# A causal attention inside a one-core megakernel gets a schedule table of its own; VectorE's other work is spread over its short units

## The chip, the cores and the metric

The kernel runs on one core of one Trainium2 chip. The metric is the device time of one execution in microseconds (us). Engine names: PE is TensorE (matmul), DVE is VectorE, ACT is ScalarE, POOL is GpSimd, and SP is SyncE, which here only issues DMAs. "L689" is line 689 of the kernel before; the change adds lines, so the same instruction has a slightly higher number in the changed kernel (L689 becomes L698, L1423 becomes L1436, L865 becomes L873).

## What is computed

Eight sequences of 512 tokens, width 128, pass through four blocks, each inside `x = x + layernorm(block(layernorm(x)))`:

```python
x = L0_attn_x                                             # (8, 512, 128)
x = x + _layernorm(_L0_attn_ref(_layernorm(x, axis=-1), ...))   # 16 heads, no mask
x = x + _layernorm(_L0_ffn_ref(_layernorm(x, axis=-1), ...))    # 8 experts, top 2
x = x + _layernorm(_L1_attn_ref(_layernorm(x, axis=-1), ...))   # 16 heads, 4 kv groups, causal, rope
x = x + _layernorm(_L1_ffn_ref(_layernorm(x, axis=-1), ...))    # token shift, squared relu, sigmoid gate
```

The third is where most of the change lies:

```python
Xr = rope(X); Q = Xr @ W_q.T; K = Xr @ W_k.T; V = Xr @ W_v.T     # 16 q heads, 4 kv heads of width 8
scores = einsum('bghsd,bgtd->bghst', Q, K) / sqrt(8) + triu(-1e9)
out = einsum('bghst,bgtd->bghsd', softmax(scores), V) @ W_o.T
```

## The kernel before, in words

The program has four stretches: first attention, experts (`moe_*`, 23 tiles of 512 gathered tokens), second (causal) attention, and the last block (`mix_*`). In the causal attention a **block** b is one sequence, and a **step** b has 16 **units** u = 0..15 (4 head groups g times 4 tiles t of 128 tokens). Every engine walks through the same steps and units in a fixed program order (`run_steps`), and semaphores tie them together.

In step b, unit u, PE makes two kinds of scores. `score_t` gives the scores of block b with keys on the partitions; ACT takes their exponential and `values` multiplies them with V. `score` gives the scores of 8 units later (`score_unit`: from u = 8 on these are of block b+1), of which DVE takes the row maxima (`maximum`, L689, two instructions a unit). Because of the causal mask the tile t is 512, 384, 256 or 128 wide, so units 0, 4, 8, 12 are wide and units 3, 7, 11, 15 narrow. A **quarter** below is four units, from one wide unit to the next.

All other matmuls of the step go through one PSUM bank, `PM`, one item at a time: the table `MISC` (line 65) says at which unit. PE computes an item at the end of its unit (an item at u-0.5 goes in the middle of unit u); ACT or DVE empties the bank in the next unit, and PE's next item waits until it is empty (`pe.wait_ge(S["misc_free"], n - 1)`), with all scores behind it in PE's order. The items are: `xT` (transpose of the normalised input of block b+2), `q`, `k`, `v` (projections), `m0`..`m3` (the maxima of a head group, transposed; DVE copies them to `MT`, L747, and SP's `load_max`, L865, moves them into the operand rows, and `score_t` of that group waits for it), `oT0`..`oT3` (a group's output, transposed; DVE divides it with L724 and L727, `RL` and `XO`), `xoT` and `out` (output projection).

Around a step: DVE takes the statistics of block b+2 in unit 0 and 1 (`project`), POOL normalises and rotates it (`normalise_input`, `rotate`, result `XR`) and splits q and k into three bf16 terms (`split`, L396 to L399, four chained operations each). SP writes the terms to DRAM (`to_scratch`, L835) and reads them back as operands (`load_half`, L859 and L860). For block b+3 POOL fetches the two expert outputs of each token (`fetch`, L1416, eight indirect DMAs), and DVE weighs, adds, normalises and adds them to X (`weigh` L1423, `combine` L1429, statistics, `add` with L277 and L1441). POOL normalises and adds the output of block b-1 (`add_output`).

The step before step 0, `OPENING_STEP` (b = -1), has only scores and projections; the table `OPENING` sets its items, in both attentions. The step before that, b = -2, is done beside the last expert tiles (`beside`). The first attention has the same steps and the same code, with tables `MISC` and `OPENING`, no mask and all tiles 512 wide.

## Time and profile before

| what | us |
|---|---|
| median of 3 runs | 1156.0 (1154.29 to 1157.29) |
| profiled execution, its own time | 1156.58 |
| its span in the trace | 1154.8 |
| busy in the span: PE / DVE / ACT / POOL | 966.6 / 881.9 / 697.0 / 579.6 |
| first attention, its opening included | 28.8 to about 460 |
| last expert matmuls end, causal attention starts | about 680 |
| causal attention, steps 0 to 8 | 714 to about 1100 |

The profiled execution is 0.6 us from the median. Times below are us from the start of the span. Where a row ends in [1.46 <-DVE XO L727], the engine sat idle for 1.46 us just before that instruction, and what released it was DVE's instruction at L727 that writes XO. In the rows of stretches the columns are the stretch, its length, and busy us of PE, PEld (weight loads), DVE, ACT and POOL with the number of instructions in brackets (in rows 7 PE's alone); then PEclk, the DMA engines' busy share and GB/s. PEclk is the TensorE clock granted, 1.00 being 2.4 GHz and 0.50 being 1.2 GHz; a value in between is a mean over a stretch with both.

### The profile page before, as it was taken

To read this page: it belongs to the slowest core of one execution; us is meant where nothing else is said; L and a number is where in the kernel's file an instruction comes from. 1 tells how busy PE (TensorE), PEld (TensorE's weight loads), DVE (VectorE), ACT (ScalarE), POOL (GpSimd) and SP (SyncE) were. 2 spreads that over 40 slices of the span, in tenths; PEclk is the share of its full clock that TensorE was granted. 3 is DMA by queue.
4 is the path that set the end of the run, shared out by engine and by line. 5 is a ranking of instruction groups with operands and counts; after the bars stand their busy time and mean duration, and the time that the engine had idled before them with its cause. 6 is when DMAs were issued, how large, how long until landed. Compare 5 with 4: busy or idle time off the path is not lost.

```text
span 1154.8 us, 23160 instructions
## 1 busy us (share of the span) xinstructions
PE 966.6 (84%) x8129; PEld 469.8 (41%) x8129; DVE 881.9 (76%) x1977; ACT 697.0 (60%) x1415; POOL 579.6 (50%) x711
## 2 busy tenths in 40 slices
PE   1699999989899999429999865899989999998763
PEld 0123323323232332218887642445444444454442
DVE  4889989798978886337779876777777787678496
ACT  1278877677767787307777622755656556567641
POOL 1423446675848362542153755847668664311154
PEclk9899999899989998859999975988989889899886
DMA  7455362626344423216787642221121321200011
GB/s 207 102 156 162 130 193 97 200 98 184 119 157 133 143 86 126 85 59 194 249 260 229 202 140 64 69 57 56 53 59 40 86 61 29 78 3 3 1 28 46
DMA packets 86940, 128.30 MB, mean 111 GB/s; under 512 B 12324, under 2 KB 59684, under 8 KB 85796
## 3 DMA queue, kind: packets, MB, share of 16 engines
q1 hardware_dynamic: 82728, 118.42, 34.1%
q0 software_dynamic: 4096, 8.40, 2.4%
q8 instruction: 65, 1.06, 0.4%
q14 instruction: 51, 0.42, 0.1%
HBM read 64.13 MB, written 62.13 MB: 109 GB/s over the span
## 4 chain that ended last, share of the span: by engine, by line
PE 29%; DVE 10%; POOL 9%; issue 4%; ACT 3%; DMA 1%; SPq 0%; POOLq 0%; DVEq 0%; ACTq 0%
PE PV L484 5%; PE PS L1184 3%; PE PS L1186 3%; PE PS L1185 3%; PE PS L527 3%; DVE MX L689 3%; PE PS L497 2%; DVE stat L248 2%; PE PS L507 1%; POOL XN L277 1%; ACT arena L629 1%; PE PM L447 1%; POOL rstd L272 1%; PE PS L537 1%; PE PV L1195 1%
## 5 line engine op out<-in xcount | busy, mean ns | idle before, releaser
L689 DVE TENSOR_REDUCE MX<-PS 128x2 f32<-128x1024 f32 (+3 forms) x512 | 517.7, 1017 | 144.2 <-PE PS L537 81.7
L629 ACT ACTIVATE arena<-PS 128x512 f32<-128x512 f32 (+3 forms) x1024 | 476.6, 518 | 203.1 <-PE PS L507 110.9
L527 PE MATMUL PS<-ops 48*128 48x512 bf16 (+3 forms) x1024 | 312.0, 368 | 48.3 <-DVE MX L689 27.0
L497 PE MATMUL PS<-ops 50*128 50x512 bf16 (+3 forms) x1024 | 315.8, 362 | 32.8 <-DMA ops<-MT 16.6
L484 PE MATMUL PV<-arena,VO 128*32 128x512 f32 (+3 forms) x2048 | 252.7, 568 | 1.2 <-ACT arena L629 1.2
L527 PEld LDWEIGHTS PS<-ops 48*128 48x128 bf16 x1024 | 82.3, 96 | 278.8 <-issue 180.8
L269 POOL TENSOR_TENSOR ve<-mv,eps 128x4 f32<-128x4 f32 x56 | 15.0, 268 | 257.3 <-DVE mv L257 256.7
L497 PEld LDWEIGHTS PS<-ops 50*128 50x128 bf16 x1024 | 88.1, 94 | 114.2 <-ACT arena L629 70.2
L537 PE MATMUL PS<-W 64*128 64x64 bf16 x1024 | 109.2, 199 | 0.0
L507 PE MATMUL PS<-W 64*128 64x64 bf16 x1024 | 107.5, 196 | 0.0
L507 PEld LDWEIGHTS PS<-W 64*128 64x128 bf16 x1024 | 89.2, 100 | 18.9 <-issue 3.9
L1307 DVE TENSOR_TENSOR HL<-H,HH 128x512 fp32r<-128x512 f32 x92 | 70.5, 766 | 21.9 <-ACT HH L1251 20.3
L537 PEld LDWEIGHTS PS<-W 64*128 64x128 bf16 x1024 | 80.8, 101 | 12.1 <-issue 5.4
L1284 POOL TENSOR_TENSOR ZL<-ZF,ZH 128x512 fp32r<-128x512 f32 x23 | 30.2, 1314 | 86.8 <-ACT ZH L1265 79.0
L1060 POOL DMA_INDIRECT grouped_rows<-ZB,SLOT x64 | 63.3, 989 | 19.5 <-issue 18.0
L1247 ACT ACTIVATE H<-PS,PARAMS 128x512 f32<-128x512 f32 x92 | 61.0, 694 | 10.6 <-PE PS L1186 10.4
L272 POOL TENSOR_TENSOR rstd<-ve,minus_half 128x4 f32<-128x4 f32 x56 | 59.7, 1066 | 4.4
L484 PEld LDWEIGHTS PV<-arena,VO 128*32 128x32 f32 x2048 | 41.4, 111 | 46.5 <-issue 37.2
L396 POOL TENSOR_TENSOR SPL<-QS,zero 128x512 bf16<-128x512 f32 (+1 forms) x30 | 33.5, 1117 | 45.1 <-ACT QS L597 40.2
L1416 POOL DMA_INDIRECT YG<-grouped_rows,SLOT x48 | 46.3, 965 | 13.9 <-issue 13.9
L430 PE MATMUL PM<-XNT,W 128*128 128x512 f32 (+1 forms) x64 | 40.8, 723 | 7.6 <-DVE XO L727 5.2
L1016 POOL TENSOR_TENSOR GAP<-TOPS 128x4 f32<-128x4 f32 x8 | 1.6, 200 | 87.3 <-DVE SELS L961 87.3
(176 smaller groups left out, 1605.5 us busy)
## 6 DMA issues: line engine op xcount, KB each, us to landing
WB<-expert_weights SPq DMA_DIRECT2D x46, 512.0 KB, 5.0
grouped_rows<-RT SPq DMA_DIRECT2D x80, 256.0 KB, 2.7
ops<-scratch_q SPq DMA_DIRECT2D x64, 192.0 KB, 3.8
expert_weights<-WST SPq DMA_DIRECT2D x8, 1024.0 KB, 7.0
scratch_q<-SPL SPq DMA_DIRECT2D x16, 384.0 KB, 2.6
ops<-scratch_k SPq DMA_DIRECT2D x32, 192.0 KB, 4.2
ZTK<-grouped_rows SPq DMA_DIRECT2D x23, 256.0 KB, 4.5
grouped_rows<-YOUT SPq DMA_DIRECT2D x23, 256.0 KB, 4.1
```

Source lines behind the costliest of these rows:

```text
L272: pool.tensor_tensor(rstd[:, slot, :], ve[:, slot, :], minus_half[:, :].to_broadcast([128, NT]), ALU.pow).then_inc(chain, 1)
L484: m = pe.matmul(PV[32 * j:32 * j + 32, q0(t):T], VO[:, b % 2, t, kv, :], P[:, u % 4, j, q0(t):T], start=(t == 0), stop=(t == NT - 1))
L497: return pe.matmul(ONE_B[j][:, q0(t):T], KO[r, b % 2, keys_at(h), t * 128:(t + 1) * 128], QO[r, b % 2, h // 2, q0(t):T], start=True, stop= ...
L507: return pe.matmul(ONE_B[j][:, first:first + TILE_ROWS], CAUSAL[r, 1, piece, :], CAUSAL[r, 0, piece, at:at + TILE_ROWS], start=False, stop ...
L527: return pe.matmul(PAIR_A[j // 2][:, at:at + keys(i)], QO[r, b % 2, h // 2, i * 128:(i + 1) * 128], KO[r, b % 2, keys_at(h), 0:keys(i)], s ...
L537: return pe.matmul(PAIR_A[j // 2][:, first:first + TILE_ROWS], CAUSAL[r, 2, piece, :], CAUSAL[r, 0, piece, at:at + TILE_ROWS], start=False ...
L629: nc.scalar.activation(P[:, u % 4, 2 * half + j, q0(t):T], ONE_B[j][:, q0(t):T], ACT.Exp).then_inc(S["p_ready"], 1)
L689: nc.vector.tensor_reduce(MX[:, b % 2, g, i, :].rearrange("p (r k) -> p r k", r=2)[:, :, j // 2], PAIR_A[j // 2].rearrange("p (r s) -> p r ...
L1060: pool.indirect_dma_start(RS, bass.IndirectOffsetOnAxis(ap=SLOT[:, n, k, i:i + 1], axis=0), ZB[:, n % 3, i, :], None).then_inc(r_scattered ...
L1247: nc.scalar.activation(H[:, k, :], hidden_bank(k), ACT.Gelu, bias=bias1(n, k)).then_inc(e_h, 1)
L1307: nc.vector.tensor_tensor(HL[:, n % 2, k, :], H[:, k, :], HH[:, n % 2, k, :].bitcast(F32), ALU.subtract).then_inc(e_hl, 1)
L1416: pool.indirect_dma_start(fetched(n)[:, k, i, :], None, RS, bass.IndirectOffsetOnAxis(ap=SLOT[:, n, k, i:i + 1], axis=0)).then_inc(c_in[n ...
```

## The change

- The causal attention gets its own table, `CAUSAL_MISC`, and `OPENING`, which both attentions use, is reordered (`m0` at unit 12 instead of 15, its copy in DVE's unit 13 and its load in SP's, ahead of the q write, now at 14).
- Input statistics, normalisation and rotation of a step start at unit 2 (`input_at`) instead of 0; POOL's splits go from units 9, 11 to 12, 13, and `add_output` from 8 to 7.
- DVE's expert work goes from units 10, 11, 15 to 7, 10, 11, 14, 15. In the opening it moves behind unit 15, and the scaling and adding behind unit 1 of step 0.
- POOL issues both halves of a fetch after unit 0 instead of 4 and 6.
- SP writes q at unit 14 and k at unit 0 of the next step (before: both at 12) and reads both halves at unit 2 (before: one at 15, one at 1). Beside the expert tiles the q and k writes and the first operand loads go one or two tiles earlier and ahead of the tile's store; ACT gets a wait for the last stores behind the experts.

The diff; left out are the split of `combine`/`add` into four functions (the same instructions) and the unit numbers for PE and ACT beside the experts:

```diff
 LEAD = 8
-OPENING = {10: ("xT", "project"), 11: ("q", "project"), 12: ("k", "project"), 13: ("v", "prepare"),
-           15: ("m0", "prepare")}
+CAUSAL_MISC = {0: ("oT3", "finish"), 1: ("m1", "attend"), 3: ("xoT", "finish"), 4: ("out", "finish"),
+               5: ("m2", "attend"), 6.5: ("oT0", "attend"), 8: ("xT", "project"), 9: ("m3", "attend"),
+               10.5: ("oT1", "attend"), 11: ("q", "project"), 12: ("k", "project"), 13: ("m0", "prepare"),
+               14.5: ("oT2", "attend"), 15: ("v", "prepare")}
+OPENING = {10: ("xT", "project"), 11: ("q", "project"), 12: ("m0", "prepare"), 13: ("k", "project"),
+           14: ("v", "prepare")}
 FIRST_STEP, LAST_STEP = -2, NB
...
                 return next(u for u, name in plan(b).items() if name == item)
+
+            def input_at(b):
+
+                return 2 if causal and b > OPENING_STEP else 0
...
                     st = stages(b)
-                    if u == 1 and "project" in st:
+                    if u == input_at(b) + 1 and "project" in st:
                         rstd_of(pool, PRE, eps5, S["pre_stats"], (b + 3) * 2, S["pre_rstd"], (b + 2) * 2)
                         if b > OPENING_STEP:
                             normalise_input(pool, b)
-                    if u == 2 and "project" in st and roped:
+                    if u == input_at(b) + 2 and "project" in st and roped:
                         rotate(b)
-                    if u == 8 and "finish" in st:
+                    if u == (7 if causal else 8) and "finish" in st:
                         rstd_of(pool, POST, eps5, S["post_stats"], b * 2, S["post_rstd"], (b - 1) * 2)
                         if b < LAST_STEP - 1:
                             add_output(pool, b)
-                    if u in (9, 11) and "project" in st and b > FIRST_STEP:
-                        split(pool, b, int(u == 11))
+                    late = (12, 13) if causal and b > OPENING_STEP else (9, 11)
+                    if u in late and "project" in st and b > FIRST_STEP:
+                        split(pool, b, late.index(u))
                 return unit
 
...
+                        if u - 1 in plan(b) and i < 2:
                             read_item(b, u - 1, i)
-                        if b != OPENING_STEP and u - 0.5 in plan(b) and i >= 2:
+                        if u - 0.5 in plan(b) and i >= 2:
                             read_item(b, u - 0.5, i - 2)
                         if group and "attend" in st and i >= 2:
                             split_max(b, group, i - 2)
...
                             finish(b, u, i)
-                    if b == OPENING_STEP and u == UNITS - 1:
-                        read_item(b, place(b, "m0"), 0)
...
+                    before = b != FIRST_STEP and "project" in stages(b - 1)
+                    if u == 0 and before and causal and b > 0:
+                        to_scratch(b - 1, 1)
+                    if u == 1 and before and not causal:
                         load_half(b - 1, 1)
-                    if u == 12 and "project" in st:
+                    if u == 2 and before and causal and b >= 0:
+                        for half in range(2):
+                            load_half(b - 1, half)
+                    if u == (13 if b == OPENING_STEP else UNITS - 1) and "prepare" in st:
+                        load_max(b + 1, 0, misc_count(b, place(b, "m0")))
+                    if u == (12 if b != OPENING_STEP and not causal else 14) and "project" in st:
                         to_scratch(b, 0)
-                        if b != OPENING_STEP:
-                            to_scratch(b, 1)
-                    if u == UNITS - 1 and "prepare" in st:
-                        load_max(b + 1, 0, misc_count(b, place(b, "m0")))
-                    if u == UNITS - 1 and b == OPENING_STEP:
+                    if u == (12 if b != OPENING_STEP else UNITS - 1) and "project" in st and (
+                            b == OPENING_STEP or not causal):
                         to_scratch(b, 1)
-                    if u == UNITS - 1 and "project" in st:
+                    if u == UNITS - 1 and "project" in st and not causal:
                         load_half(b, 0)
-                return unit
+                return unit, to_scratch, load_half
...
+                beside(i)
                 if is_tile(i - 1):
                     store(i - 1)
-                beside(i)
 
         FETCH_FIRST = [at("YG_early", [128, 2, 2, NT, D], arena_at + 28 * TILE), at("YG", [128, 2, 2, NT, D], spare_at)]
...
+                for p in range(2):
+                    act.wait_ge(e_st[p], (TILES + 1 - p) // 2 * 16)
                 after = interleave(act, mix_scalar, (0, 1, 2), (0, 1, 1))
...
-                    if u in (4, 6) and 3 <= n < NB:
-                        fetch(pool, n, int(u == 6))
-                    if u == 13 and n < NB:
+                    if u == 0 and 3 <= n < NB:
+                        for k in range(2):
+                            fetch(pool, n, k)
+                    if u == (10 if b == OPENING_STEP else 11) and n < NB:
                         combined_rstd(pool, n)
                     mixing(b, u)
...
-                    if u == 10 and n < NB:
+                    if b > OPENING_STEP and n < NB:
+                        if u == 7:
+                            weigh(v, n)
+                        if u == 10:
+                            combine(v, n)
+                        if u == 11:
+                            combined_stats(v, n)
+                        if u == 14:
+                            scale_combined(v, n)
+                        if u == 15:
+                            add(v, n)
+                    if (b, u) == (OPENING_STEP, UNITS - 1):
                         weigh(v, n)
-                    if u == 11 and n < NB:
                         combine(v, n)
-                    if u == 15 and n < NB:
-                        add(v, n)
+                        combined_stats(v, n)
+                    if (b, u) == (0, 1):
+                        scale_combined(v, 2)
+                        add(v, 2)
                     if (b, u) == (NB - 1, 0):
                         mix_constants(v)
...
                 def beside(i):
-                    if i in (21, 22):
-                        unit2(FIRST_STEP, 12 if i == 21 else UNITS - 1)
+                    if i in (20, 21):
+                        to_scratch2(FIRST_STEP, i - 20)
+                    if i == 22:
+                        for half in range(2):
+                            load_half2(FIRST_STEP, half)
                 moe_sync(sp, beside)
                 run_steps(OPENING_STEP, LAST_STEP, unit2, lambda b, u: None)
```

On DVE in the opening step, from the maxima of block 0's first unit on, before (MX are maxima, YG, YM the fetched expert outputs, MS and MT the maxima on their way to the operands):

```order
L689 TENSOR_REDUCE MX<-PS 128x2 x6
L1423 TENSOR_TENSOR YG<-YG,GATE 128x1024
L689 TENSOR_REDUCE MX<-PS 128x2 x2
L1429 TENSOR_TENSOR YM<-YG 128x512
L248 BN_STATS stat<-YM 128x6 x4
L255 MEMSET stat 128x1
L257 BN_AGGR mv<-stat 128x2 x4
L689 TENSOR_REDUCE MX<-PS 128x2
L700 TENSOR_SCALAR MS<-MX 128x8x2
L689 TENSOR_REDUCE MX<-PS 128x2
L704 SCALAR_TENSOR_TENSOR MS<-MX,MS 128x8x2
L689 TENSOR_REDUCE MX<-PS 128x2 x6
```

and in the changed kernel:

```order
L698 TENSOR_REDUCE MX<-PS 128x2 x9
L709 TENSOR_SCALAR MS<-MX 128x8x2
L698 TENSOR_REDUCE MX<-PS 128x2
L713 SCALAR_TENSOR_TENSOR MS<-MX,MS 128x8x2
L757 COPY MT<-PM 8x512
L698 TENSOR_REDUCE MX<-PS 128x2 x6
L1436 TENSOR_TENSOR YG<-YG,GATE 128x1024
L1442 TENSOR_TENSOR YM<-YG 128x512
L252 BN_STATS stat<-YM 128x6 x4
L259 MEMSET stat 128x1
L261 BN_AGGR mv<-stat 128x2 x4
```

The weighing (YG), adding (YM) and statistics stood between the sixth and the ninth maxima; now all sixteen maxima and the MT copy come first.

On DVE at the end of a steady step, from the copy of the step's m0 (`MT`) in unit 14 to the first maxima of the next step, before:

```order
L747 COPY MT<-PM 8x512
L689 TENSOR_REDUCE MX<-PS 128x2 x2
L724 RECIPROCAL RL<-PM 128x16
L689 TENSOR_REDUCE MX<-PS 128x2
L727 TENSOR_TENSOR XO<-PM,RL 128x4x32
L689 TENSOR_REDUCE MX<-PS 128x2
L277 TENSOR_SCALAR YM<-YM,mv,rstd 128x128 x4
L1441 TENSOR_TENSOR X<-X,YM 128x512
L248 BN_STATS stat<-X 128x6
L689 TENSOR_REDUCE MX<-PS 128x2
```

and in the changed kernel:

```order
L757 COPY MT<-PM 8x512
L698 TENSOR_REDUCE MX<-PS 128x2 x2
L281 TENSOR_SCALAR YM<-YM,mv,rstd 128x128 x4
L698 TENSOR_REDUCE MX<-PS 128x2
L734 RECIPROCAL RL<-PM 128x16
L698 TENSOR_REDUCE MX<-PS 128x2
L737 TENSOR_TENSOR XO<-PM,RL 128x4x32
L1460 TENSOR_TENSOR X<-X,YM 128x512
L698 TENSOR_REDUCE MX<-PS 128x2
```

Of the instructions behind the last narrow maximum, the scaling of YM (L277) now stands ahead of unit 15's maxima, the statistics of X are gone from the wide unit, and the division (RL, XO) is of an item that PE computes in the middle of unit 15.

On SP, from the q writes of a steady step on, before:

```order
L835 DMA scratch_q<-SPL 128x3x512
L835 DMA scratch_q<-SPL 128x2x512
L835 DMA scratch_q<-SPL 128x512
L835 DMA scratch_k<-SPL 32x3x512
L835 DMA scratch_k<-SPL 32x2x512
L835 DMA scratch_k<-SPL 32x512
L865 DMA ops<-MT 2x2x512 x2
L859 DMA ops<-scratch_k 48x2x512
L860 DMA ops<-scratch_q 48x4x512
L859 DMA ops<-scratch_k 48x2x512
L860 DMA ops<-scratch_q 48x4x512
L865 DMA ops<-MT 2x2x512 x2
```

and in the changed kernel:

```order
L843 DMA scratch_q<-SPL 128x3x512
L843 DMA scratch_q<-SPL 128x2x512
L843 DMA scratch_q<-SPL 128x512
L873 DMA ops<-MT 2x2x512 x2
L843 DMA scratch_k<-SPL 32x3x512
L843 DMA scratch_k<-SPL 32x2x512
L843 DMA scratch_k<-SPL 32x512
L873 DMA ops<-MT 2x2x512 x2
L867 DMA ops<-scratch_k 48x2x512
L868 DMA ops<-scratch_q 48x4x512
L867 DMA ops<-scratch_k 48x2x512
L868 DMA ops<-scratch_q 48x4x512
```

The step's first maxima load (ops<-MT) stood behind the q and k writes and ahead of all operand loads; now it stands between q and k, and eight operand loads stand together ahead of the loads of the maxima of groups 2 and 3.

## Rows read from the trace of the kernel before

**Rows 1.** Busy time by stretch: steps 0 to 5, then quarters of steps 3 to 6

```profile
727.67:1009.77 282.10, 258.23 (x3428) 133.04 (x3426) 215.47 (x488) 170.68 (x440) 175.93 (x195) 0.90 0.21 58
842.44:856.41 13.97, 12.36 (x148) 6.83 (x146) 9.81 (x26) 6.84 (x20) 9.13 (x10) 0.76 0.26 80
856.41:868.18 11.77, 10.48 (x144) 5.08 (x142) 9.36 (x24) 7.03 (x19) 7.14 (x10) 0.86 0.31 77
868.18:879.44 11.26, 10.11 (x152) 5.80 (x150) 8.47 (x17) 7.06 (x20) 8.74 (x11) 1.00 0.20 55
879.44:890.10 10.66, 10.51 (x144) 4.87 (x142) 9.43 (x24) 7.50 (x20) 8.38 (x9) 1.00 0.06 15
985.42:998.03 12.61, 9.72 (x148) 5.46 (x146) 7.89 (x15) 6.83 (x20) 6.62 (x7) 1.00 0.34 105
998.03:1009.77 11.74, 11.74 (x144) 5.71 (x142) 7.46 (x14) 7.08 (x20) 0.00 (x0) 0.71 0.34 77
1020.11:1029.91 9.80, 9.27 (x140) 4.69 (x138) 7.73 (x20) 6.66 (x19) 5.65 (x7) 1.00 0.01 3
```

**Rows 2.** PE's longer waits: first attention's step 0, then causal steps 3, 5, 7

```profile
52.57 0.61 PE L497 MATMUL PS<-ops 50*128 50x512 bf16 x2 [3.64 <-DMA ops<-MT]
...
844.51 0.85 PE L433 MATMUL PM<-W,XNT 128*128 128x32 f32 x3 [1.46 <-DVE XO L727]
...
858.31 0.50 PE L527 MATMUL PS<-ops 48*128 48x384 bf16 x1 [1.29 <-DVE MX L689]
...
869.96 0.63 PE L427 MATMUL PM<-W,XR 128*128 128x128 f32 x4 [1.15 <-POOL XR L664]
...
996.50 0.39 PE L497 MATMUL PS<-ops 50*128 50x512 bf16 x1 [2.74 <-DMA ops<-MT]
...
1048.50 0.66 PE L469 MATMUL PM<-W,XO 128*128 128x128 f32 x4 [0.82 <-DVE XO L727]
```

**Rows 3.** SP's queue at the end of step 5

```profile
992.54 1.46 SPq L835 DMA_DIRECT2D scratch_k<-SPL  x3
994.05 1.29 SPq L865 DMA_DIRECT2D ops<-MT  x2
```

**Rows 4.** POOL in order of time: rstd of the input, step 3

```profile
860.55 0.20 POOL L269 TENSOR_TENSOR ve<-mv,eps 128x4 f32<-128x4 f32 x1 [8.28 <-DVE mv L257]
```

**Rows 5.** Groups by line over one step (842.44 to 890.10): busy, mean ns

```profile
L1423 DVE TENSOR_TENSOR YG<-YG,GATE 128x1024 f32<-128x1024 f32 x1 | 1.2, 1216 | 0.0
L277 DVE TENSOR_SCALAR YM<-YM,mv,rstd 128x128 f32<-128x128 f32 x4 | 1.1, 340 | 0.0
L1416 POOL DMA_INDIRECT YG<-grouped_rows,SLOT x8 | 7.7, 968 | 2.4 <-issue 2.4
L397 POOL TENSOR_TENSOR RES<-QS,SPL 128x512 f32<-128x512 f32 (+1 forms) x2 | 2.3, 1152 | 0.2
```

**Rows 6.** The causal opening in order of time: PE, then DVE

```profile
685.24 0.62 PE L527 MATMUL PS<-ops 48*128 48x512 bf16 x2 [6.04 <-DMA ops<-scratch_q]
...
681.10 1.11 DVE L277 TENSOR_SCALAR XN<-X,mv,rstd 128x128 f32<-128x128 f32 x4 [0.90 <-POOL rstd L272]
686.09 5.53 DVE L689 TENSOR_REDUCE MX<-PS 128x2 f32<-128x1024 f32 x6 [3.87 <-PE PS L537]
698.40 1.77 DVE L1423 TENSOR_TENSOR YG<-YG,GATE 128x1024 f32<-128x1024 f32 x1 [6.79 <-DMA YG<-grouped_rows,SLOT]
...
702.86 1.19 DVE L689 TENSOR_REDUCE MX<-PS 128x2 f32<-128x1024 f32 x1
...
710.67 0.41 DVE L747 COPY MT<-PM 8x512 bf16<-8x512 bf16 x1
...
715.05 1.23 DVE L689 TENSOR_REDUCE MX<-PS 128x2 f32<-128x1024 f32 x1 [1.89 <-PE PS L537]
```

**Rows 7.** PE busy and clock: start of the first attention, and behind unit 4's wait

```profile
50.00:60.00 10.00, 7.14 (x31) 0.53 0.62 153
869.00:879.00 10.00, 9.04 (x137) 1.00 0.16 44
```

More of the change, by code:

```diff
@@ L352, in plan @@
             def plan(b):
-                at = OPENING if b == OPENING_STEP else MISC
+                at = OPENING if b == OPENING_STEP else CAUSAL_MISC if causal else MISC
                 items = {u: at[u][0] for u in at if at[u][1] in stages(b)}
@@ L710, in project @@
                     src = lambda i: xcols(b + 2, i)
-                    if u == 0 and i == 0 and ready is not None:
+                    first = input_at(b)
+                    if u == first and i == 0 and ready is not None:
                         v.wait_ge(ready, b + 3)
-                    if u == 0:
+                    if u == first:
                         stats_tile(PRE, src, S["pre_stats"], i)
-                    if u == 1 and i == 0:
+                    if u == first + 1 and i == 0:
                         aggregate(v, PRE, S["pre_stats"], (b + 2) * 2)
@@ L811, in unit @@
                             project(b, u, i)
-                        if b != OPENING_STEP and u - 1 in plan(b) and i < 2:
+                        if u - 1 in plan(b) and i < 2:
                             read_item(b, u - 1, i)
-                        if b != OPENING_STEP and u - 0.5 in plan(b) and i >= 2:
+                        if u - 0.5 in plan(b) and i >= 2:
                             read_item(b, u - 0.5, i - 2)
@@ L1429, in combine, with combined_stats @@
             nc.vector.tensor_tensor(mixed(n)[:, :, :], fetched(n)[:, 0], fetched(n)[:, 1], ALU.add).then_inc(c_sum, 1)
+        def combined_stats(v, n):
             v.wait_ge(c_sum, n + 1)
@@ L1434, in combined_rstd, with scale_combined @@
             rstd_of(pool, ROUTE, eps5, c_stats, (n + 1) * 2, c_rstd, n * 2)
+        def scale_combined(v, n):
+            normalise(v, ROUTE, lambda i: mixed(n)[:, i, :], lambda i: mixed(n)[:, i, :], c_rstd, (n + 1) * 2, c_ln)
         def add(v, n):
-            normalise(v, ROUTE, lambda i: mixed(n)[:, i, :], lambda i: mixed(n)[:, i, :], c_rstd, (n + 1) * 2, c_ln)
             v.wait_ge(c_ln, n + 1)
@@ L1611, in beside @@
                     if i in (17, 18, 19):
-                        misc2(FIRST_STEP, (4, 8, 10)[i - 17])
+                        misc2(FIRST_STEP, (8, 11, 12)[i - 17])
                 moe_tensor(pe, beside)
@@ L1690, in beside @@
                         combine(v, int(i == 20))
+                        combined_stats(v, int(i == 20))
                     if i in (13, 21):
+                        scale_combined(v, int(i == 21))
                         add(v, int(i == 21))
@@ L1718, in _ @@
                 sp.dma_start(PARAMS[:, 0:NE, :], params.rearrange("e p c -> p e c")).then_inc(p_in, 16)
-                run_steps(FIRST_STEP, LAST_STEP, sync1(sp), lambda b, u: route_sync(sp, b, u))
+                unit1, _, _ = sync1(sp)
+                run_steps(FIRST_STEP, LAST_STEP, unit1, lambda b, u: route_sync(sp, b, u))
                 sp.dma_start(CAUSAL_ROWS, causal).then_inc(masks, 16)
                 sp.wait_ge(z_cleared[0], CLEARED_BLOCKS)
-                unit2 = sync2(sp)
+                unit2, to_scratch2, load_half2 = sync2(sp)
                 def beside(i):
-                    if i in (21, 22):
-                        unit2(FIRST_STEP, 12 if i == 21 else UNITS - 1)
+                    if i in (20, 21):
[3 more added lines that the diff above has]
+                            load_half2(FIRST_STEP, half)
                 moe_sync(sp, beside)
```

3 lines of the change are left out of this document (1 added, 2 removed).

## Prediction

> **What bounds the kernel now.** I read the busy time by stretch first. Over steps 0 to 5 of the causal attention (282.10 us, 47.0 a step) PE is busy 258.23 us, and POOL 175.93, so PE is the engine to follow [rows 1]. The four quarters of step 3 then show that PE is not equally fast in them: 13.97, 11.77, 11.26 and 10.66 us, together 47.66, for nearly the same number of matmuls (144 to 152), and the first two at clocks of 0.76 and 0.86 [rows 1]. A quarter of step 6 with the clock at 1.00, no wait and no projection takes 9.80 [rows 1]. So about 5 us a step are waits and what follows them.
>
> PE in order of time names them [rows 2]: in unit 12 the projection v waits 1.46 us for DVE's division of oT1, which DVE reaches only behind its expert work and a wide maximum; in unit 1 the scores wait 1.29 for a wide maximum, in front of which DVE scaled and added expert outputs; in unit 4 xT waits 1.15 for POOL's XR. In step 5 DVE has no expert work, the clock is 1.00, and another wait shows: 2.74 for the maxima m0 in unit 0. SP's queue says why: the k writes are issued at 992.54, and only behind them, at 994.05, the load of the maxima [rows 3]. The quarter behind that wait runs at 0.71 and takes 11.74 [rows 1].
>
> There are two openings. In the causal one DVE takes its first maximum at 686.09, stands for 6.79 us before the weighing at 698.40, for the fetch, and comes to unit 12 at 702.86 and to step 0 at 715.05 [rows 6]. In the first attention PE waits 3.64 us for m0 at 52.57 [rows 2], and the 10 us around it have a clock of 0.53 [rows 7].
>
> **The change, part by part.** I work out the new quarters from rows without the old waits.
>
> *Units 0 to 3.* The wide unit 0 loses the input statistics and the scaling (1.1 us [rows 5]) that stood ahead of it; adding alone stays, behind unit 15. The 1.29 wait goes, with the low clock. The statistics move to units 2 and 3, where DVE gets about 1.3 us more; it had over 3 us more in units 10 and 11 before (weighing 1.22 [rows 5], adding, statistics), and that quarter took 10.66 at full clock [rows 1]. I take 10.2, between 9.80 and 10.66.
>
> *Units 4 to 7.* 11.26 less the 1.15 for XR is 10.1. XR is now due at unit 8, four units later, while its input starts two units later. I take 10.1.
>
> *Units 8 to 11.* Before, 10.66 with two projections; the quarter with none took 9.80, so one costs 0.43. One goes, xT comes (about 0.2), and a new wait appears: q at unit 11 stands directly behind oT1, computed in the middle of that unit, so PE must wait until DVE has taken the unit's second maximum and divided. The nearest row is 0.82 for a PE item behind a division, the upper one 1.46 [rows 2]; DVE is a little late here, since 0.9 to 1.1 us of expert work (scaling 1.1 [rows 5]) stand one unit ahead. I take 1.05, nearer 0.82. That gives 10.66 - 0.43 + 0.2 + 1.05 = 11.5.
>
> *Units 12 to 15.* Step 5 gives this quarter at full clock: 12.61 - 2.74 = 9.87 with v in it. k comes (0.43), and v stands behind oT2 as q does behind oT1 (1.05): 11.35.
>
> *The m0 load.* It now stands behind the q writes alone. POOL starts the q split at unit 12, behind the expert statistics' rstd, and four chained operations of 1.15 at most [rows 5] make 4.6 us; the writes take about 1.5 of SP's time and the load about 2.5 to land (994.05 to 996.50). From the start of unit 12: 1.7 + 4.6 + 1.5 + 2.5 = 10.3, against a quarter of 11.35. It lands in time by 1 us. The eight operand loads at unit 2 cost SP some 4 to 8 us, ahead of the m2 load of unit 5; PE wants both at unit 8, some 15 us behind unit 2.
>
> *POOL.* In step 3 it is busy 9.13 + 7.14 + 8.74 + 8.38 = 33.4 us [rows 1], plus 2.4 between the fetches [rows 5], 35.8 of the new 43.2. The chain split q, split k, fetch (eight times 0.97 and 0.3, 10 us), then rstd, normalise and rotate (9.4 us from its first instruction in step 3 to PE's xT at 869.96 [rows 2, 4]) runs from unit 12 to about 19 us into the next step; xT wants it at the end of unit 8, about 22.5. Covered by 3.5 us.
>
> A step is thus 10.2 + 10.1 + 11.5 + 11.35 = 43.2 instead of 47.0. Over six steps, 3.8 times 6 is 23 us. I take 22, since a short wait of about 0.2 for oT3 in unit 0 is likely.
>
> *The causal opening.* The operand loads go out behind the last-but-one expert tile instead of behind its store, so PE's wait of 6.04 us at 685.24 shrinks until DVE is the last: it ends its normalisation at 681.10 + 1.11 = 682.2 [rows 6], 3.9 us before its first maximum now. From there 6.5 us of maxima for units 8 to 11 and 2 for the q projection, which PE makes at half clock, bring unit 12 to 691 instead of 702.86. Units 12 to 15 took 702.86 to 710.67, 7.8 us; m0, k and v now all stand among them and each holds the next scores (m0 must wait for DVE's split of unit 12), so I take 10.5, to 701.5. There the fetched rows, landed at 698.40, are weighed, added and measured (3.5 us), and step 0's first maximum comes at about 705.2 instead of 715.05: 9.9 us gained. Some goes back: POOL's k split now stands behind those statistics (to 711), the fetch of step 0 behind it (to 721), and XR 9.4 us behind that (to 730), while PE reaches the end of unit 8 at about 729. I take 1.3 of wait and 1.2 of clock: 7.4 remain.
>
> *The first opening.* m0 is loaded three units earlier, so the 3.64 wait goes and about 2 us of half clock with it [rows 7]; DVE loses about 1.3 when PE holds unit 13's scores behind m0. 4.3 us remain. This attention waits for nothing else that stays put, so I count it in full.
>
> *The rest.* The expert tiles keep their instructions; ACT's new wait for the last stores ends before it has anything to do: POOL's fetch, which waits for the same stores, was under way long before DVE's 698.40 [rows 6]. In steps 7 and 8 oT3 is two units earlier; nothing to 2 us gained, taken as 0.
>
> The sum is 22 + 7.4 + 4.3 = 33.7. Against the profiled execution's own 1156.6 that is 1122.9; the median of the runs is 0.6 lower, which I leave in the rounding: 1123.
>
> **The rivals.**
> (a) *The forecast*, with waits of 0.7 to 1.2 and the openings between 8 and 14 together: 1115 to 1133. Chance 0.50.
> (b) *The two new waits bring the clock down.* The row of 1.15 us was followed by a clock of 1.00 [rows 7], those of 1.29 and 1.46 lie in quarters of 0.86 and 0.76 [rows 1]. A new wait of 1.05 lies near the border. The quarter of 13.97 against 9.87 + 1.46 prices one fall at 2.6 us; in the five steps with expert work one fall a step gives 13 us back, two give 26: 1136 to 1149. Chance 0.25.
> The Trainium skill ("TensorE: Matmul & The Clock Gate", section "HAM oscillation — how this bites in real kernels") describes waits that recur in every tile and bring the clock down each time, so that the cost is paid at each of them. By that rule each of the ten waits would cost, which is case (b) at its upper end; the trace agrees for 1.29 and 1.46 us and not for 1.15 [rows 2, 7].
> (c) *The first maxima still come late*, because the q split starts late (POOL's `add_output` and rstd ahead of it) and m0 queues behind its writes. If the 2.74 wait of step 5 with 1.5 of clock stood in every step, 6 times 4.2 is 25: about 1148. Speaking against it are the 1 us above. Chance 0.07.
> (d) *Slower than before: POOL becomes the bound.* Fetch, XR and the splits now form one chain around the step. xT waits once that chain is more than 3.5 us longer than worked out; the gain of a step is eaten at 3.8 more, so from 7.3 us on (20% on POOL's 35.8) it decides, and at 10 us, with a clock fall a step, the steps cost 6 times (6.5 + 2.6 - 3.8) = 32 more: about 1176 with the openings' gain. Its instructions are timed in the trace beside the same neighbours, which speaks against it. Chance 0.05.
> (e) *More*: the waits fall under 0.5 us and the steps reach 41 to 42, with steps 7 and 8 quicker: 1104 to 1114. Chance 0.10.
> (f) *The table does little*, because the openings' gain is lost to DMA or to the later chain and a step gains under 1 us: 1150 to 1158. Chance 0.03.
>
> **How the numbers follow.** The range reaches from inside (e) to the upper end of (b): 1109 to 1148, leaving out half of (e), some of (b) and (c), and (d) and (f). A measurement of this kernel can tell 0.3%, 3.5 us, from no change. Faster by more: (a), (b), (c), (e), and part of (f): 0.92. Within: 0.03. Slower: (d): 0.05.
>
> **What would show it.** Right: no PE wait for XO in unit 12, none for a maximum in unit 1; q and v behind waits near 1 us with the clock at 1.00; steps 0 to 5 near 43 us; step 0's first causal maximum near 705; no m0 wait at 52. Wrong: PEclk under 0.9 over steps 0 to 5 (b), PE waiting for `ops<-MT` in unit 0 (c), or for XR in unit 8 of every step (d).

## The result, and the profile after

The changed kernel takes 1145.5 us (median of 20 runs, 1140.0 to 1157.1), the kernel before 1153.3 in the same comparison (1149.4 to 1158.4): ratio 0.993, interval 0.991 to 0.995. It is faster by 0.7%, or 8 us, where 33 were forecast. The profiled execution took 1146.04 us, 10.5 less than that of before; its span is 1144.2, with PE busy 969.3 us of it, DVE 889.0, ACT 698.9 and POOL 576.3.

The first view is the one of [rows 1]. Its first row runs from unit 4 of step 0 to unit 4 of step 6, six steps long, as the first of [rows 1] does; it is called steps 0 to 5 here too, and a single step below is counted from unit 4 to unit 4 where nothing else is said. Then come units 12 to 15 of step 2, the four quarters of step 3 (from 847.37 on), units 12 to 15 of step 5, where DVE has no expert work, the quarter behind them, and last the last quarter of step 7.

```profile
716.15:995.53 279.38, 257.44 (x3431) 134.20 (x3427) 220.22 (x488) 172.51 (x439) 176.22 (x199) 0.94 0.23 57
834.05:847.37 13.32, 11.82 (x148) 6.31 (x146) 9.92 (x19) 7.42 (x21) 11.65 (x11) 0.88 0.29 90
847.37:858.51 11.14, 10.92 (x147) 5.66 (x143) 8.46 (x23) 7.22 (x19) 6.24 (x9) 0.84 0.26 67
858.51:868.95 10.44, 10.18 (x148) 5.71 (x146) 9.38 (x25) 6.61 (x18) 9.50 (x13) 1.00 0.36 79
868.95:880.66 11.71, 10.65 (x146) 5.30 (x144) 9.52 (x24) 7.47 (x20) 4.79 (x7) 1.00 0.01 2
880.66:894.38 13.72, 11.43 (x145) 5.95 (x145) 10.64 (x19) 7.39 (x20) 11.98 (x12) 0.91 0.28 85
973.94:985.73 11.79, 10.73 (x150) 5.64 (x148) 8.19 (x14) 7.35 (x20) 7.98 (x8) 1.00 0.27 86
985.73:995.53 9.80, 9.39 (x144) 5.05 (x142) 7.30 (x14) 7.08 (x19) 0.00 (x0) 1.00 0.23 52
1059.73:1078.43 18.70, 14.35 (x100) 7.36 (x98) 5.02 (x23) 11.18 (x23) 1.56 (x2) 0.67 0.01 1
```

Against 282.10 us in [rows 1] the six steps gained 2.7 us, not 22. From step 1 on units 4 to 11 are near the forecast (but for units 8 to 11 of step 2, 12.84 with a fall of the clock), while in steps 0 to 4 units 12 to 15 take 13.1 to 14.1 us (forecast 11.35), and the clock falls at their end. With no expert work on DVE they take 11.79, and the quarter behind them 9.80 at full clock: steps 0 to 4 average 47.1 us and step 5 takes 43.7, where 43.2 was forecast for all.

PE in order of time, as in [rows 2], shows at the end of step 3 the wait of v, twice as long as forecast; the wait of q is shown at step 0 and has the same length in every step. The window under them is the 7 us behind v's wait, at a clock of 0.57.

```profile
737.01 1.12 PE L438 MATMUL PM<-XNT,W 128*128 128x512 f32 x2 [0.78 <-DVE XO L737]
...
891.24 1.31 PE L441 MATMUL PM<-W,XNT 128*128 128x32 f32 x8 [2.13 <-DVE XO L737]
```

```profile
891.00:898.00 7.00, 6.76 (x60) 3.93 (x64) 3.95 (x8) 3.86 (x8) 5.17 (x7) 0.57 0.26 70
```

v waits 2.13 us in steps 0, 1, 3 and 4 and 1.40 in step 2. The waits of [rows 2] for XO in unit 12, for MX in unit 1 and for the maxima m0 in unit 0 are gone. DVE shows why v waits:

```profile
887.43 2.79 DVE L281 TENSOR_SCALAR YM<-YM,mv,rstd 128x128 f32<-128x128 f32 x4
...
890.14 0.41 DVE L698 TENSOR_REDUCE MX<-PS 128x2 f32<-128x256 f32 x1
890.48 0.24 DVE L734 RECIPROCAL RL<-PM 128x16 f32<-128x16 f32 x1
890.64 0.35 DVE L698 TENSOR_REDUCE MX<-PS 128x2 f32<-128x256 f32 x1
890.92 0.27 DVE L737 TENSOR_TENSOR XO<-PM,RL 128x128 f32<-128x128 f32 x1
```

The four instructions that scale the expert outputs took 1.1 us before [rows 5], here 2.79, and unit 15's maxima and the division XO stand behind them. POOL was idle beside them before; now it is in the middle of the k split:

```profile
886.37 1.15 POOL L405 TENSOR_TENSOR RES<-QS,SPL 32x512 f32<-32x512 f32 x1
887.59 1.07 POOL L406 TENSOR_TENSOR SPL<-RES,zero 32x512 bf16<-32x512 f32 x1
888.73 1.14 POOL L407 TENSOR_TENSOR SPL<-RES,SPL 32x512 bf16<-32x512 f32 x1
```

The causal opening, as in [rows 6], PE and then DVE:

```profile
677.65 0.40 PE L535 MATMUL PS<-ops 48*128 48x512 bf16 x2 [0.98 <-DMA ops<-scratch_q]
...
691.84 0.58 PE L448 MATMUL PM<-ident_b,MS 128*8 128x128 bf16 x4 [2.27 <-DVE MS L713]
```

```profile
679.59 5.53 DVE L698 TENSOR_REDUCE MX<-PS 128x2 f32<-128x1024 f32 x6
...
699.00 1.22 DVE L1436 TENSOR_TENSOR YG<-YG,GATE 128x1024 f32<-128x1024 f32 x1
...
702.18 1.19 DVE L698 TENSOR_REDUCE MX<-PS 128x2 f32<-128x1024 f32 x1
```

Step 0's first maximum comes at 702.18 instead of 715.05, 12.9 us earlier (forecast 9.9); 2.5 of these were won earlier, since the last expert matmul starts at 676.04 instead of 678.57. In the first attention's opening the wait of 3.64 us at 52.57 is gone, and two others stand there:

```profile
42.37 0.58 PE L448 MATMUL PM<-ident_b,MS 128*8 128x128 bf16 x4 [2.37 <-DVE MS L713]
50.72 0.37 PE L535 MATMUL PS<-ops 48*128 48x512 bf16 x1 [1.29 <-DVE MX L698]
```

### The profile page after: what moved, and what is told of

The parts are those of the page before. It is cut to its first block, busy times and chain, and to the rows that moved or that the text cites. A ratio compares the mean times of both kernels' runs of the same rounds, so it can differ in the third digit from the quotient of the medians.

```text
span 1144.2 us, 23161 instructions
## 1 busy us (share of the span) xinstructions
PE 969.3 (85%) x8129; PEld 474.5 (41%) x8129; DVE 889.0 (78%) x1977; ACT 698.9 (61%) x1415; POOL 576.3 (50%) x711
## 4 chain that ended last, share of the span: by engine, by line
PE 37%; DVE 9%; POOL 4%; issue 3%; ACT 3%; DMA 0%; POOLq 0%; DVEq 0%; ACTq 0%; SPq 0%
PE PV L492 6%; PE PS L535 5%; PE PS L505 3%; PE PS L1197 3%; PE PS L1199 3%; PE PS L1198 3%; PE PS L515 2%; PE PM L455 2%; PE PM L438 2%; DVE MX L698 1%; ACT arena L637 1%; PE PS L545 1%; DVE stat L252 1%; PE PM L441 1%; PE PV L1208 1%
## 5 line engine op out<-in xcount | busy, mean ns | idle before, releaser
L505 PE MATMUL PS<-ops 50*128 50x512 bf16 (+3 forms) x1024 | 318.0, 361 | 29.0 <-ACT arena L637 20.7
L535 PE MATMUL PS<-ops 48*128 48x512 bf16 (+3 forms) x1024 | 312.2, 368 | 32.9 <-DVE MX L698 16.5
L492 PE MATMUL PV<-arena,VO 128*32 128x512 f32 (+3 forms) x2048 | 245.0, 552 | 1.2 <-ACT arena L637 1.2
L535 PEld LDWEIGHTS PS<-ops 48*128 48x128 bf16 x1024 | 82.0, 96 | 249.1 <-issue 168.8
L505 PEld LDWEIGHTS PS<-ops 50*128 50x128 bf16 x1024 | 88.0, 94 | 112.3 <-ACT arena L637 77.3
L545 PE MATMUL PS<-W 64*128 64x64 bf16 x1024 | 111.4, 199 | 0.0
L515 PE MATMUL PS<-W 64*128 64x64 bf16 x1024 | 110.0, 196 | 0.0
L515 PEld LDWEIGHTS PS<-W 64*128 64x128 bf16 x1024 | 89.6, 100 | 18.5 <-issue 5.6
L1260 ACT ACTIVATE H<-PS,PARAMS 128x512 f32<-128x512 f32 x92 | 60.9, 693 | 10.6 <-PE PS L1199 10.5
L492 PEld LDWEIGHTS PV<-arena,VO 128*32 128x32 f32 x2048 | 41.3, 110 | 47.5 <-issue 39.1
L455 PE MATMUL PM<-W,OT 128*128 128x128 f32 x256 | 45.1, 302 | 3.4 <-ACT XR L614 1.6
```

Source lines behind the costliest of these rows:

```text
L455: m = pe.transpose(PM[:, i * 128:(i + 1) * 128], OT[:, i * 128:(i + 1) * 128], ident)
L492: m = pe.matmul(PV[32 * j:32 * j + 32, q0(t):T], VO[:, b % 2, t, kv, :], P[:, u % 4, j, q0(t):T], start=(t == 0), stop=(t == NT - 1))
L505: return pe.matmul(ONE_B[j][:, q0(t):T], KO[r, b % 2, keys_at(h), t * 128:(t + 1) * 128], QO[r, b % 2, h // 2, q0(t):T], start=True, stop= ...
L515: return pe.matmul(ONE_B[j][:, first:first + TILE_ROWS], CAUSAL[r, 1, piece, :], CAUSAL[r, 0, piece, at:at + TILE_ROWS], start=False, stop ...
L535: return pe.matmul(PAIR_A[j // 2][:, at:at + keys(i)], QO[r, b % 2, h // 2, i * 128:(i + 1) * 128], KO[r, b % 2, keys_at(h), 0:keys(i)], s ...
L545: return pe.matmul(PAIR_A[j // 2][:, first:first + TILE_ROWS], CAUSAL[r, 2, piece, :], CAUSAL[r, 0, piece, at:at + TILE_ROWS], start=False ...
```

## The experiments

Theory A: the loss is the scaling in unit 14, which, stretched beside POOL's k split, makes v wait, and the clock falls behind that wait. Rival B: the places 10.5 and 14.5 of oT1 and oT2 cost whatever DVE does. Rival C: the lateness only moves on. Each version below is an edit of the changed kernel unless said; version 1 is the kernel of run 1, and so on. Times are medians, and the ratio, with its 95% interval, is to the kernel before on the same chip. The chip differs between runs 1 to 4, 5 and 8 to 10, 6 and 7, and 11 and 12, so across these groups the ratios tell more than the medians; the changed kernel has 0.993 (0.991 to 0.995).

**1. Scaling behind unit 15.**

```diff
-                        if u == 14:
-                            scale_combined(v, n)
                         if u == 15:
+                            scale_combined(v, n)
                             add(v, n)
```

> The changed kernel with one edit: in steps 0 to 4 DVE scales the expert outputs (YM<-YM,mv,rstd, four instructions) behind unit 15 instead of behind unit 14. Theory A (the scaling in unit 14 holds up DVE's division of oT2, so v waits 2.13 us and the clock falls): v's wait goes to the 0.78 us that steps 5 and 6 show, the clock stays at 1.00 through the end of the step, a step of 1 to 4 goes from 47.1 to about 44 us, the whole to 1130 to 1134 us against 1145.5. Rival B (the places 10.5 and 14.5 are the cause, whatever DVE does): the two waits of 0.78 are enough for the clock to fall, the time stays at 1141 to 1146. Rival C (the lateness only moves, to the wide maximum of unit 0 behind the scaling): PE shows a wait for MX in unit 0 or 1, 1138 to 1143.

Measured: 1133.0 us, ratio 0.9795 (0.976 to 0.983), 12.5 us less than the changed kernel. v waits 0.78 in each of its steps:

```profile
886.03 1.08 PE L441 MATMUL PM<-W,XNT 128*128 128x32 f32 x8 [0.78 <-DVE XO L737]
```

Counted in stretches of 1 us, the granted clock falls under 0.97 seven times in steps 0 to 5 of the changed kernel (41 us of them), four times here (22 us); before the change it was eleven times (67 us). B is ruled out as the whole cause, and C too: no wait for MX came up in unit 0 of these steps. A has the time right. Its claim that the clock then holds to the end of each step is not borne out: behind 0.78 it still fell in some.

**2. oT1 and oT2 at whole units, scaling left in unit 14.**

```diff
-               10.5: ("oT1", "attend"), 11: ("q", "project"), 12: ("k", "project"), 13: ("m0", "prepare"),
-               14.5: ("oT2", "attend"), 15: ("v", "prepare")}
+               10: ("oT1", "attend"), 11: ("q", "project"), 12: ("k", "project"), 13: ("m0", "prepare"),
+               14: ("oT2", "attend"), 15: ("v", "prepare")}
```

> The changed kernel with oT1 and oT2 at units 10 and 14 instead of 10.5 and 14.5; the scaling stays behind unit 14. The division of oT2 then stands one maximum of 0.35 us earlier on DVE and its matmuls half a unit earlier on PE. Theory A: q's wait goes from 0.78 to under 0.2, but v's only from 2.13 to about 1.5, since the scaling of 2.79 us still stands ahead of it; the clock still falls in some steps; 1136 to 1142 us. Rival B (the places are the cause): both waits and the falls of the clock go, 1128 to 1133.

Measured: 1131.4, ratio 0.9797 (0.977 to 0.983). The time is B's, the mechanism is not: v waits longer than ever, 2.68 us, since the scaling took 3.11, and the clock falls in every step that has it (six falls, 46 us).

```profile
887.48 1.08 PE L441 MATMUL PM<-W,XNT 128*128 128x32 f32 x8 [2.68 <-DVE XO L737]
```

```profile
883.68 3.11 DVE L281 TENSOR_SCALAR YM<-YM,mv,rstd 128x128 f32<-128x128 f32 x4
...
887.16 0.27 DVE L737 TENSOR_TENSOR XO<-PM,RL 128x128 f32<-128x128 f32 x1
```

What it gains is elsewhere: in steps 1 to 4 the quarter of units 8 to 11 goes to 10.62 us (from 11.71, in step 2 from 12.84), and units 12 to 15 of step 5, which has no scaling, go from 11.79 to 10.37. So the places 10.5 and 14.5, with a wait of 0.78 behind each, cost 1.1 to 1.4 us apiece with the clock at 1.00, and B holds for those.

**3. Both edits.**

> Both edits: scaling behind unit 15, oT1 and oT2 at units 10 and 14. Theory A: no wait over 0.3 us ahead of q and v in any step, steps 1 to 5 at 42.7 to 43.5 us, and steps 5 to 7 about 1 us shorter each as well; 1126 to 1130 us in all. Rival B: the same time as with the places alone. Rival C: a wait for MX in unit 0 or 1, 1134 to 1139.

Measured: 1114.4, ratio 0.9642 (0.960 to 0.969), 31 us less than the changed kernel. The medians of the two edits alone add up to 26.6 us, and by the ratios the difference to their sum is 2 us; the intervals don't tell it from none. Steps 1 to 5 take 41.3 to 42.5 us, counted from unit 0 to unit 0. Forty-one us from unit 0 of step 1 on:

```profile
751.30:792.80 41.50, 39.46 (x560) 20.82 (x559) 36.73 (x87) 27.45 (x72) 32.37 (x38) 1.00 0.26 67
```

The clock falls once in steps 0 to 5, at unit 4 of step 0. The expected gain was 12 us too small: it took the falls behind 0.78 at nothing, and it took 42.7 us or more for a step.

**4. Scaling behind unit 12, beside the q split, with no q write under way.**

```diff
-                        if u == 14:
+                        if u == 12:
                             scale_combined(v, n)
```

> The changed kernel with the scaling behind unit 12, where POOL works on the q split and SP has not yet issued the q writes. It tells what stretches the scaling from 1.11 to 2.79 us in unit 14: if it is POOL's split beside it, the four instructions take over 2 us here too; if it is the q writes or the m0 load on the DMA engines, they take 1.1 us. In both cases v's wait is 0.78 and the time is near that of the kernel with the scaling behind unit 15, 1130 to 1136 us; if the stretched scaling makes m0 or k late, up to 3 us more.

Measured: 1164.1, ratio 1.008 (1.005 to 1.011), 18.5 us slower than the changed kernel. The scaling took 3.66 us with the DMA engines at a share of 0.02, and PE's scores stood behind it:

```profile
887.77 3.66 DVE L281 TENSOR_SCALAR YM<-YM,mv,rstd 128x128 f32<-128x128 f32 x4
```

```profile
887.00:891.00 4.00, 2.68 (x37) 1.10 (x36) 4.00 (x6) 2.46 (x6) 3.77 (x4) 1.00 0.02 6
```

```profile
892.35 0.28 PE L535 MATMUL PS<-ops 48*128 48x256 bf16 x1 [2.67 <-DVE MX L698]
```

DMA traffic is not what stretches it. The expected time was wrong by 30 us: I had priced the stretched scaling only by m0 and k, and not by unit 13's maxima, which stand directly behind it with PE waiting for their banks. Three of POOL's operations lay beside the scaling, from 887.89 to 891.34. Units 12 to 15 took 16.6 to 17.6 us.

**5. POOL's k split on 32 columns.**

```diff
-                src = QS[0:n, k, :]
+                w = 32 if k and causal and b > OPENING_STEP else T
+                src = QS[0:n, k, 0:w]
...
```

The four operations of the split take `0:w` in the same way.

> The changed kernel, scaling behind unit 14 and oT2 at 14.5 as changed, but POOL's k split of steps 0 to 5 works on 32 instead of 512 columns (the other columns of the keys keep older values, so the outputs are not the reference's; same instructions and DMAs). If POOL's long elementwise operations beside DVE stretch the scaling: YM<-YM takes about 1.1 to 1.4 us in unit 14 instead of 2.79, v waits 0.78, the clock stays at 1.00, and the time is that of the kernel with the scaling behind unit 15, 1131 to 1135 us. If the DMA traffic or the place itself stretches or delays it: 2.79 us and a wait of 2.13 remain, 1143 to 1147.

Measured: 1136.3, ratio 0.9843 (0.980 to 0.989). The scaling is back at 1.11 us in the same place, with the DMA engines at a share of 0.80:

```profile
880.29 1.11 DVE L281 TENSOR_SCALAR YM<-YM,mv,rstd 128x128 f32<-128x128 f32 x4
```

```profile
880.00:882.00 2.00, 1.97 (x35) 1.14 (x34) 1.92 (x7) 0.70 (x4) 1.70 (x2) 1.00 0.80 263
```

With run 4 this settles the stretch: it is POOL's elementwise work, not DMA and not the place. The shortened split ends 1.0 us before the scaling starts; beside the scaling POOL issues the fetch, and that did not stretch it. Of the five steps with scaling v waits 0.78 in three, 0.86 in step 0 and 1.53 in step 3, where PE's last scores of unit 15 came late (DVE stood 0.90 us for them; the cause is open). The clock fell five times (35 us), where I had expected it to stay at 1.00. The time is 1 us over what I expected, and by the ratios not told apart from version 1.

**6. oT1 alone at unit 10, on version 1.**

> The version with the scaling behind unit 15 (1133.0 us), and oT1 alone moved from 10.5 to 10; oT2 stays at 14.5. It prices the two waits apart. If each wait costs by itself: the quarter of units 8 to 11 goes from 11.71 to 10.62 us in steps 0 to 5 and from 10.2 to 9.64 in step 6, 7 us in all, 1125 to 1127; the rest of the way to 1114.4 (12 us) is then v's. If the two act only together through the clock (either gone, the clock holds): under 1120.

Measured: 1131.4, ratio 0.980 (0.976 to 0.984), against 0.9795 (0.976 to 0.983) of version 1: no gain that the runs show. The quarter of units 8 to 11 did go from 11.71 to 10.62, but v still waits 0.78, and now the clock fell behind it in most steps (six falls, 41 us, against four). Step 3's last quarter and the one behind it:

```profile
867.08:878.86 11.78, 10.84 (x147) 5.72 (x146) 9.95 (x19) 7.30 (x21) 10.44 (x10) 0.98 0.30 93
878.86:890.97 12.11, 11.83 (x145) 5.88 (x142) 8.40 (x23) 7.09 (x20) 8.39 (x10) 0.74 0.36 89
```

Neither reading foresaw this. In this trace the saving of one wait came back as falls behind the other; with both gone (version 3) the clock held from step 1 on.

**7. oT0 at unit 6 as well, on version 3.**

> The version with both edits (1114.4 us), and oT0 at 6 instead of 6.5 as well. No projection stands behind oT0, and PE shows no wait of over 0.3 us in units 4 to 7 (10.44 us in every step): no change, 1112 to 1117. If half a unit's shift of an item costs by itself, whatever stands behind it, it gains 0.5 us a step: 1110 to 1112.

Measured: 1112.0, ratio 0.9627 (0.959 to 0.966), against 0.9642 (0.960 to 0.969): between the two expectations and not told apart by the time. The quarters are clear, units 4 to 7 of step 2 in version 3 and here:

```profile
761.53:771.97 10.44, 10.18 (x148) 5.70 (x146) 9.25 (x25) 6.62 (x18) 9.76 (x14) 1.00 0.41 90
```

```profile
754.34:764.22 9.88, 9.73 (x148) 5.53 (x146) 9.30 (x25) 6.56 (x18) 9.30 (x13) 1.00 0.41 90
```

oT0 in the middle of its unit costs 0.55 us in every step at full clock. The trace shows where, at the start of unit 7 of step 2, PE in version 3 and then here:

```profile
767.77 0.23 PE L535 MATMUL PS<-ops 48*128 48x128 bf16 x1
768.03 0.23 PE L505 MATMUL PS<-ops 50*128 50x128 bf16 x1
...
768.52 0.64 PE L492 MATMUL PV<-arena,VO 128*32 128x256 f32 x8
```

```profile
760.43 0.66 PE L455 MATMUL PM<-W,OT 128*128 128x128 f32 x4
761.02 0.23 PE L535 MATMUL PS<-ops 48*128 48x128 bf16 x1
761.02 0.23 PE L505 MATMUL PS<-ops 50*128 50x128 bf16 x1
...
761.36 0.64 PE L492 MATMUL PV<-arena,VO 128*32 128x256 f32 x8
```

In version 3 `score_t` (L505) starts 0.26 us behind `score` (L535): it needs the exponentials of unit 6 out of its bank, and ACT takes those from 767.59 to 768.25. From the first score to `values` (L492) PE takes 0.75 us. Here PE computes oT0 (L455) meanwhile, the two scores start together, and it takes 0.34. So an item at the end of a unit fills a short stand for ACT that the item in the middle leaves open; this is read from the trace, no run tests it by itself. The places of oT1 and oT2 cost 1.1 to 1.4 us, more than their waits of 0.78; the rest may be the same thing.

**8. The causal opening's DVE work as before** (weigh behind unit 10, add and statistics behind 11, scale and add behind 15, POOL's rstd at 13).

> The changed kernel with DVE's expert work in the causal opening where it was before (weigh behind unit 10, add and statistics behind 11, scale and add behind 15), POOL's rstd behind unit 13. The fetched rows land at about 695 us, and DVE comes to unit 10 at about 686, so it stands some 9 us and the rest of the opening comes behind it. By the prediction's reckoning (this order is most of the 9.9 us of the opening) step 0's first maximum comes 6 to 8 us later and the time is 1150 to 1154 us. Rival: step 0 is then free of the scaling and adding in its unit 1 and of the late XR (its first two quarters took 2.4 us more than before the change), so 2 to 3 us come back: 1148 to 1150.

Measured: 1155.4, ratio 1.001 (0.999 to 1.004): 9.9 us more than the changed kernel, over the top of what I expected. PE waits while DVE stands for the fetch:

```profile
696.91 0.62 PE L535 MATMUL PS<-ops 48*128 48x512 bf16 x2 [9.65 <-DVE MX L698]
```

This one part of the change is worth about as much as the whole change (7.8 us): all its other parts together, the new table with them, came to nothing clear of noise.

**9. and 10. The first attention's opening as before**, on the changed kernel and on version 3.

> The changed kernel with the first attention's opening as before (table, the copy of m0 behind unit 15, its load at unit 15, the q write at unit 12); all else as changed. By the prediction the new opening is worth 4.3 us: 1149 to 1151 against 1145.5. The trace after shows the 3.64 us wait gone but a new one of 2.37 at unit 12 and 1.29 behind it, and the same code ends the first attention anywhere from 470.1 to 473.4 us in three traces, so the rival: worth under 1.5 us, 1144 to 1147.

> The version with both edits (scaling behind unit 15, oT1 and oT2 at whole units; 1114.4 us) with the first attention's opening as before. If the new first opening is worth 4.3 us: 1118 to 1119. If it is worth under 1.5: 1113 to 1116.

Measured: 1147.6, ratio 0.995 (0.992 to 0.998), and 1113.6, ratio 0.964 (0.960 to 0.968). The first is 2.1 us up, the second 0.9 down, both inside their intervals: the new opening is worth 0 to 2 us, not 4.3. Version 10 also shows that short waits of q and v don't keep the clock up by themselves. Its causal attention has the instructions of version 3, q waits 0.25 us in step 1 and v shows no wait, and yet the clock falls at the start of step 2; in the 20 us ahead PE shows two waits, this 0.25 for q and 0.25 for m0 at 793.73:

```profile
795.00:802.00 7.00, 7.00 (x64) 3.27 (x63) 5.01 (x10) 3.63 (x8) 5.17 (x7) 0.51 0.26 67
```

Version 3 kept its clock at the same place behind a longer wait for m0 (0.47 us at 792.27).

**11. and 12. The old table in steps 7 and 8**, on the changed kernel and on version 7.

```diff
-                at = OPENING if b == OPENING_STEP else CAUSAL_MISC if causal else MISC
+                at = OPENING if b == OPENING_STEP else CAUSAL_MISC if causal and b < NB - 1 else MISC
```

> The changed kernel, but steps 7 and 8 keep the old table (oT3 at 2, oT0 at 7, oT1 at 11, oT2 at 14, out at 6). Between unit 4 of step 6 and unit 0 of step 8 the changed kernel took 82.9 us against 79.1 before, nearly all in step 7's last quarter (18.70 against 16.57, in four traces the same), where the clock is at 0.50. If the new table's places in step 7 cause it: that quarter goes back to about 16.6 and the time to 1143 or 1144. If it is only when the clock happens to fall, which moves with what comes before: no change, 1144 to 1147.

> The best version so far (scaling behind unit 15, oT0, oT1 and oT2 at whole units; 1112.0 us) with the same edit to steps 7 and 8. If the new table costs in step 7: 1110 us. If not: 1111 to 1115, since oT3 and out are two units later again.

Measured: 1142.4, ratio 0.988 (0.984 to 0.991), and 1109.4, ratio 0.9622 (0.960 to 0.965) against 0.9627. Step 7's last quarter went from 18.70 to 16.25 us on the changed kernel, but the intervals with and without the edit touch, and the same quarter takes 15.94 to 16.69 us in versions 1, 2, 3, 6, 7 and 10, which keep the new table there (some of them pay in the quarter ahead, up to 14.23 against 11.59). So the 18.70 goes with where the clock happens to fall at least as much as with the table; a loss by the table is not shown. The last is the fastest version, 3.8% under the kernel before; version 7 is not told apart from it.

## Why the prediction was right and wrong

The direction was right and the time lies in the range, at its upper end; the time was off by 22 us, and of the forecast gain of 33 us 8 came. Of the rivals it is (b) that came true by the time (1136 to 1149), by the mechanism only in part: the clock did fall about once a step, but behind a wait of v twice as long as the 1.05 that (b) goes by. Behind q's wait of 0.78 it fell in one step of the six, at 830.

**The step that failed** is the term of the new wait v in "Units 12 to 15": "v stands behind oT2 as q does behind oT1 (1.05): 11.35". It measured 2.13 us in four of the five steps with expert work and the quarter 13.1 to 14.1. Two things were wrong in it. The scaling was taken at the 1.1 us of [rows 5], where POOL was idle beside it; the change puts POOL's k split two units later and DVE's scaling one unit earlier, I never asked what would run beside what, and it took 2.79. And v was priced like q, though only v has the scaling directly ahead of the division that it waits for (q's wait is 0.78). Runs 1 and 5 take the cause away in two ways, and 12.5 and 9.2 us come back. Against their forecasts units 12 to 15 of steps 0 to 4 are 11.0 us too long together, and the quarters behind them, in part at a low clock, 3.7; these are 15 of the 19 us by which the steps fell short. Most of the rest lies in units 4 to 11.

**The clock.** I let a wait of 1.05 pass as harmless by one row of 1.15 with a clock of 1.00 behind it [rows 2, 7]. The runs show that no single wait tells it. Behind 2.13 and 2.68 the clock fell each time; behind 0.78 it held in steps 5 and 6 of the changed kernel, fell behind the same 0.78 of step 5 in run 11, whose code is the same up to there, and fell at most step ends of run 6. With q and v waiting 0.3 or less it did not fall in steps 1 to 5 of versions 3 and 7, and fell once in version 10. What decides between 0.25 and 1.5 us is open. The Trainium skill ("TensorE: Matmul & The Clock Gate", section "HAM oscillation — how this bites in real kernels") has waits that recur in every tile pay for the clock each time. The traces agree for waits of 2.13 us and more, and not for those of 0.78. I had put this rule into rival (b), with a chance of 0.25.

**The other quarters.** The first of the four quarters that the prediction gives to step 3, 13.97, is units 12 to 15 of step 2; its sums don't hang on that. With q at 0.78, units 8 to 11 came to 11.71 (forecast 11.5) and units 4 to 7 to 10.44 (10.1); run 7 shows that 0.55 of the latter is oT0's place, which I had not costed. That q's smaller wait did not make units 8 to 11 shorter than forecast fits the same cost of oT1's place. Step 5 as a whole, 43.7, bears out the size of a step wherever DVE has no expert work.

**m0, POOL.** Both as forecast: in the changed kernel no wait of over 0.3 us for m0 in unit 0, nor for XR in unit 8 from step 1 on.

**The causal opening.** Forecast 7.4 net. Step 0's first quarter boundary came 11.5 us earlier, 9.0 of them won since the end of the experts; the next two quarters then took 11.7 each instead of 10.4 and 10.7, so about 6.6 remained by unit 12. The forecast wait of 1.3 for XR was 0.27 in this trace. Run 8 puts DVE's order in the opening alone at 9.9 us. This term was right within 3 us.

**The first opening**, 4.3, is 0 to 2: the wait of 3.64 was replaced by 2.37 for m0's own transposition and 1.29 behind it, of which I had costed 1.3.

**Steps 7 and 8**, taken at 0 to 2 gained, lost 3.7 us in the profiled execution, most of it in two places: units 12 to 15 of step 6, 11.66 instead of 10.00, with v's wait of 0.78, and step 7's last quarter at 18.70 instead of 16.57, with a clock of 0.67 instead of 0.79.

Added up: 2.7 for the steps, 9.0 for the opening, about 2.5 ahead of it and 3.7 lost behind give 10.5, which is what the two profiled executions differ by.

## What to carry to other kernels

A duration read from a trace holds only beside the same neighbours: when a schedule moves VectorE's SBUF work and GpSimd's elementwise work, list what will run beside each before pricing either. An item that waits on another engine's last instruction of the unit should get half a unit of room. Removing one of two short waits gave nothing measurable here (run 6), where the clock fell behind the one that was left; removing both gave 18.6 us (run 3 against run 1). And look for the stall of an opening first: one reordering of DVE there was worth 9.9 us, where the six steps under the new table gained 2.7.

## What the runs showed of the hardware

The same four scaling instructions of 128x128 fp32 in SBUF took 1.11 us with POOL idle or issuing indirect DMAs (run 5, DMA share 0.80). Beside POOL's elementwise operations of 1.03 to 1.15 us each they took 1.30 with the last 0.4 us of one beside them (run 6), 2.05 with one (run 3), 2.79 with two (changed kernel), 3.11 with two and a part of a third (run 2) and 3.66 with three (run 4). In each of these the four ended 0.1 to 0.9 us behind the last POOL operation beside them. A small one from 16 to 16 columns (MS from MX) went from 0.17 us to 0.54 (run 4) and 0.88 (run 2) beside them. DVE's maxima from PSUM kept their duration (1.22 wide, 0.96 next) in all of these.

The Trainium skill ("SBUF — State Buffer", section "Who interferes with whom") says that a `tensor_scalar` can run in a mode that takes the port pair which DVE shares with GpSimd, and that whichever of the two comes first holds that pair for its whole instruction. The rows of the scaling fit this: each short instruction can stand for one long POOL operation, so four in a row pay more than once. Whether these four ran in that mode no row shows.
